# A routed expert layer whose last tiles have 384 rows instead of 512, 17 of them instead of 14

### Which function is being tuned?

```python
h = relu(x @ Wr1.T + br1)
score = h @ Wr2.T + br2
_, idx = top_k(score, 2)
mask = (one_hot(idx, 8) > 0).any(axis=-2)
w = softmax(where(mask, score, -inf), axis=-1)
out = zeros_like(x)
for e in range(8):
    mid = relu(x @ W1[e].T + b1[e])            # 192 -> 768
    ye = mid @ W2[e].T + b2[e]                 # 768 -> 192
    out = out + w[..., e:e + 1] * ye
```

### What does the change do?

Tiles from number 42 on have RT = 384 rows (RJ = 3 blocks of 128) in place of 512 (TJ = 4). The kernel needs REST = 17 of them, by the same rule, so the number of tiles goes from 56 to 59 and the number of 128-row blocks from 224 to 219. All counts of blocks on semaphores go through `blocks_until`. Each tile still loads the weights of its expert. The plan divides by 384 with two more VectorE operations, and the list of spare rows is made from three groups of tokens instead of four.

```diff
-NT = (2 * ROWS_ALL + EXPERTS * (T - 1)) // T
+RJ = 3
+RT = RJ * P
 FULL = (2 * ROWS_ALL - EXPERTS * (T - 1) + T - 1) // T
+REST = (2 * ROWS_ALL - FULL * T + EXPERTS * (RT - 1)) // RT
+NT = FULL + REST
-REST = NT - FULL
-SPARE_GROUPS = 2 * T // GT
+SPARE_GROUPS = (2 * RT + GT - 1) // GT
...
+        def blocks(i):
+            return TJ if i < FULL else RJ
+        def width(n):
+            return P * blocks(n // FCH)
+        def blocks_until(i):
+            return TJ * min(i, FULL) + RJ * max(i - FULL, 0)
+        def rows_t(i):
+            flat = xT[i % DEEP][:].rearrange("p b n -> p (b n)")[:, 0:3 * P * blocks(i)]
+            return flat.rearrange("p (b n) -> p b n", b=3)
...
-                sp.dma_start_transpose(xT[q][:].bitcast(U16), slots[bass.ds(at, T), 0:XROW]).then_inc(xT_in[q], 16)
+                sp.dma_start_transpose(rows_t(i).bitcast(U16), slots[bass.ds(at, P * blocks(i)), 0:XROW]
+                                       ).then_inc(xT_in[q], 16)
                 wait(sp, gate_step, gate_steps(i - DEEP + 1))
-                wait(sp, added, 16 * TJ * (i - DEEP + 1))
+                wait(sp, added, 16 * blocks_until(i - DEEP + 1))
...
-                o = mid_bank[n % MID_PS][:]
+                o = mid_bank[n % MID_PS][:, 0:width(n)]
...
-                for j in range(TJ):
+                for j in range(blocks(i)):
                     cols = slice(j * P, (j + 1) * P)
                     o = y_bank[j // 2][:, j % 2, 0:DIM]
...
-                    step(nc.vector.tensor_scalar(tiles_i[:], waiting[:], float(T - 1), None, ALU.add))
+                    step(nc.vector.tensor_scalar(tiles_i[:], waiting[:], float(RT - 1), None, ALU.add))
                     dve.wait_ge(plan, 4)
-                    step(nc.vector.tensor_scalar(tiles_s[:], tiles_i[:], 9, None, ALU.arith_shift_right))
+                    step(nc.vector.tensor_scalar(blocks_i[:], tiles_i[:], 7, None, ALU.arith_shift_right))
                     dve.wait_ge(plan, 5)
+                    step(nc.vector.tensor_scalar(parts_i[:], blocks_i[:], 171.0, None, ALU.mult))
+                    dve.wait_ge(plan, 6)
+                    step(nc.vector.tensor_scalar(tiles_s[:], parts_i[:], 9, None, ALU.arith_shift_right))
...
-                wait(dve, added, 16 * TJ * (i - 1))
-                for j in (2, 3):
+                wait(dve, added, 16 * blocks_until(i - 1))
+                for j in range(2, blocks(i)):
...
-                    pool.wait_ge(evicted, TJ * (i + 1))
+                    pool.wait_ge(evicted, blocks_until(i + 1))
                     pool.wait_ge(gate_step, gate_steps(i + 1))
-                    wait(pool, added, 16 * TJ * i)
-                    for j in range(TJ):
+                    wait(pool, added, 16 * blocks_until(i))
+                    for j in range(blocks(i)):
```

More of the change, by code:

```diff
@@ L1368, in expert_phase @@
         tiles_i = sb("tiles_i", [P, EXPERTS], I32)
+        blocks_i = sb("blocks_i", [P, EXPERTS], I32)
+        parts_i = sb("parts_i", [P, EXPERTS], I32)
         tiles_s = sb("tiles_s", [P, EXPERTS], I32)
@@ L1371, in expert_phase @@
         tile_no = sb("tile_no", [P, REST])
-        row_no = sb("row_no", [P, TJ])
+        row_no = sb("row_no", [P, RJ])
         lane_no = sb("lane_no", [P, P])
@@ L1382, in expert_phase @@
         lane = sb("lane", [P, SPARE_TILES, EXPERTS])
[L1383 to L1387, removed]
+        in_column = sb("in_column", [P, SPARE_TILES, EXPERTS, RJ])
+        listed = sb("listed", [P, SPARE_TILES, EXPERTS, RJ], F16)
+        other_row = sb("other_row", [P, EXPERTS, RJ])
+        past_other = sb("past_other", [P, REST, RJ, EXPERTS])
+        other_f = sb("other_f", [P, REST, RJ])
         is_free = sb("is_free", [P, REST])
-        spread = sb("spread", [P, REST, TJ])
-        harmless = sb("harmless", [P, REST, TJ])
+        spread = sb("spread", [P, REST, RJ])
+        harmless = sb("harmless", [P, REST, RJ])
         past = sb("past", [P, REST, EXPERTS])
@@ L1405, in expert_phase @@
         high_row = sb("high_row", [P, REST])
[L1406 to L1411, removed]
+        above = sb("above", [P, REST, RJ])
+        below = sb("below", [P, REST, RJ])
+        valid = sb("valid", [P, REST, RJ])
+        keep = sb("keep", [P, REST, RJ], I32)
+        unused = sb("unused", [P, REST, RJ])
+        instead = sb("instead", [P, REST, RJ], I32)
         wst = [sb(f"wst{i}", [P, 2, PACK], BF16) for i in range(DEEP)]
@@ L1431, in expert_phase @@
         score_ps = small_bank[:, 0:GTILES * EXPERTS].rearrange("p (j e) -> p j e", j=GTILES)
-        spare_ps = small_bank[:, 384:384 + EXPERTS * TJ].rearrange("p (e j) -> p e j", e=EXPERTS)
+        spare_ps = small_bank[:, 384:384 + EXPERTS * RJ].rearrange("p (e j) -> p e j", e=EXPERTS)
         place_ps = small_bank[:, 256:256 + 3 * EXPERTS].rearrange("p (j e) -> p j e", j=3)
@@ L1474, in expert_phase @@
         PICK = 10
-        TILES_KNOWN = 25
+        TILES_KNOWN = 27
         LISTED = 6
         LIST_AT = 2 * COMPUTE
-        PLAN = 39
+        PLAN = 41
         SENT = 16 * 2 * GTILES
@@ L1508, in load_tile @@
                 e = sp.value_load(expert_i[0:1, i:i + 1], min_val=0, max_val=EXPERTS - 1)
-                at = sp.value_load(base_i[0:1, i:i + 1], min_val=0, max_val=EXPERTS * CAP - T)
+                at = sp.value_load(base_i[0:1, i:i + 1], min_val=0, max_val=EXPERTS * CAP - P * blocks(i))
                 wait(sp, used, FCH * (i - DEEP + 1))
@@ L1519, in load_tile @@
                     sp.wait_ge(sent[last % RING], SENT * (last // RING + 1))
-                sp.dma_start_transpose(xT[q][:].bitcast(U16), slots[bass.ds(at, T), 0:XROW]).then_inc(xT_in[q], 16)
+                sp.dma_start_transpose(rows_t(i).bitcast(U16), slots[bass.ds(at, P * blocks(i)), 0:XROW]
+                                       ).then_inc(xT_in[q], 16)
                 wait(sp, gate_step, gate_steps(i - DEEP + 1))
-                wait(sp, added, 16 * TJ * (i - DEEP + 1))
-                sp.dma_start(tail[q][:], slots[bass.ds(at, T), XROW:XROW + TAIL].rearrange("(j p) c -> p j c", p=P)
+                wait(sp, added, 16 * blocks_until(i - DEEP + 1))
+                sp.dma_start(tail[q][:, 0:blocks(i)],
+                             slots[bass.ds(at, P * blocks(i)), XROW:XROW + TAIL].rearrange("(j p) c -> p j c", p=P)
                              ).then_inc(tail_in[q], 16)
@@ L1531, in _ @@
                     load_tile(it - SELECT)
-            sp.wait_ge(added, 16 * TJ * NT)
+            sp.wait_ge(added, 16 * blocks_until(NT))
         @block.tensor
@@ L1597, in hidden @@
                 wait(pe, ml_ready, n - MID_PS + 1)
-                o = mid_bank[n % MID_PS][:]
+                o = mid_bank[n % MID_PS][:, 0:width(n)]
+                x = rows_t(i)
                 def w(b, k=P):
@@ L1602, in w @@
                     return wst[q][0:k, c // PCHUNKS, at:at + P].bitcast(F16)
[L1603 to L1606, removed]
+                nc.tensor.matmul(o, w(0), x[:, 0, :], start=True, stop=False)
+                nc.tensor.matmul(o, w(1), x[:, 1, :], start=False, stop=False)
+                nc.tensor.matmul(o, w(2), x[:, 2, :], start=False, stop=False)
+                nc.tensor.matmul(o, w(3), x[:, 0, :], start=False, stop=False)
                 if c == 0:
                     pe.wait_ge(xe_ready, i + 1)
-                nc.tensor.matmul(o, w(4, HI + 3), xe[q][:], start=False, stop=True).then_inc(mid_ready, 1)
+                nc.tensor.matmul(o, w(4, HI + 3), xe[q][:, 0:width(n)], start=False, stop=True).then_inc(mid_ready, 1)
             def project(n):
@@ L1615, in project @@
                 if c == 0:
-                    wait(pe, evicted, TJ * i)
+                    wait(pe, evicted, blocks_until(i))
                 at = W1_COLS + (c % PCHUNKS) * DIM
@@ L1751, in place_others @@
             def place_others(part):
-                shape = [P, SPARE_TILES, EXPERTS, TJ]
+                shape = [P, SPARE_TILES, EXPERTS, RJ]
                 if part == 0:
@@ L1765, in place_others @@
                     nc.vector.tensor_tensor(in_column[:], column[:].unsqueeze(3).to_broadcast(shape),
-                                            tile_no[:, 0:TJ].unsqueeze(1).unsqueeze(1).to_broadcast(shape),
+                                            tile_no[:, 0:RJ].unsqueeze(1).unsqueeze(1).to_broadcast(shape),
                                             ALU.is_equal).then_inc(listed_ready, 1)
@@ L1820, in plan_rest @@
                     dve.wait_ge(plan, 3)
-                    step(nc.vector.tensor_scalar(tiles_i[:], waiting[:], float(T - 1), None, ALU.add))
+                    step(nc.vector.tensor_scalar(tiles_i[:], waiting[:], float(RT - 1), None, ALU.add))
                     dve.wait_ge(plan, 4)
-                    step(nc.vector.tensor_scalar(tiles_s[:], tiles_i[:], 9, None, ALU.arith_shift_right))
+                    step(nc.vector.tensor_scalar(blocks_i[:], tiles_i[:], 7, None, ALU.arith_shift_right))
```

(75 more changed lines are left out.)

### Where does the old version spend its time?

How to read it: one execution, slowest core, us unless ns; L and a number is a source line. 1 busy time by engine, 2 the same in 40 slices (tenths; PEclk the granted TensorE clock), 3 DMA queues, 4 the chain that set the end, 5 groups by cost and what they waited for, 6 DMA issues and landing times. The chain is left out here.

```text
span 2057.4 us, 54475 instructions
## 1 busy us (share of the span) xinstructions
PE 1851.4 (90%) x18013; PEld 1383.3 (67%) x18013; DVE 1457.2 (71%) x4506; ACT 1288.0 (63%) x2661; POOL 1141.4 (55%) x1070
## 2 busy tenths in 40 slices
PE   4978989898889988988898479999999999999996
PEld 3656666666666666766676357777777777767775
DVE  4768898889888888889887355566555566574442
ACT  4757888888888888888887434444444444433332
POOL 5334555555555645464642366666666666664444
PEclk8879999999999999999997659999999999999998
DMA  4576565656565656565654257888888788789885
GB/s 153 159 209 188 182 184 179 193 183 192 172 197 185 204 159 194 178 204 166 197 158 139 83 166 181 210 196 197 209 195 210 192 201 208 184 204 188 186 189 79
DMA packets 362520, 373.10 MB, mean 181 GB/s; under 512 B 144516, under 2 KB 326080, under 8 KB 358272
## 3 DMA queue, kind: packets, MB, share of 16 engines
q1 hardware_dynamic: 320704, 329.03, 54.7%
q0 software_dynamic: 41664, 42.12, 12.1%
HBM read 223.20 MB, written 125.83 MB: 170 GB/s over the span
## 5 line engine op out<-in xcount | busy, mean ns | idle before, releaser
L1910 DVE SCALAR_TENSOR_TENSOR ml<-mid_bank,mh 128x512 bf16<-128x512 f32 x336 | 232.0, 691 | 326.5 <-ACT mh L2008 322.6
L2008 ACT ACTIVATE mh<-mid_bank 128x512 bf16<-128x512 f32 x336 | 200.7, 597 | 414.5 <-PE mid_bank L1609 414.5
L862 DVE TENSOR_REDUCE row_max<-s_bank 98x2 f32<-98x392 f32 x768 | 394.1, 554 | 56.1 <-PE s_bank L638 53.8
L1059 ACT ACTIVATE probs<-t_bank 98x392 f32<-98x392 f32 x768 | 340.5, 500 | 108.4 <-PE t_bank L654 104.2
L2084 POOL DMA_INDIRECT out_rows<-y_out,tail x168 | 267.2, 1591 | 160.1 <-DVE y_out L1944 113.7
L1623 PE MATMUL y_bank<-wst,mh 128*128 128x192 bf16 x1344 | 330.1, 246 | 0.8 <-DVE y_out L1944 0.8
L1626 PE MATMUL y_bank<-wst,ml 128*128 128x192 bf16 x1344 | 330.2, 246 | 0.0
L1625 PE MATMUL y_bank<-wst,mh 128*128 128x192 bf16 x1344 | 329.9, 245 | 0.0
L638 PE MATMUL s_bank<-k_stack,q_stack 96*98 96x196 f16 x1536 | 235.4, 261 | 57.5 <-DVE row_max L862 43.7
L1235 POOL TENSOR_TENSOR x_lo<-x_buf,x_hi 128x588 f16<-128x588 f32 x128 | 170.7, 1345 | 176.4 <-DVE x_b L927 81.0
L654 PE MATMUL t_bank<-q_stack,k_stack 104*98 104x196 f16 x1536 | 226.8, 261 | 38.3 <-ACT probs L1059 35.1
(11 more groups left out here) (257 smaller groups left out, 4485.2 us busy)
## 6 DMA issues: line engine op xcount, KB each, us to landing
wst<-packed SPq DMA_DIRECT2D x56, 1584.0 KB, 8.3
x_buf<-in_x_t SPq DMA_DIRECT2D x32, 1176.0 KB, 7.8
q_stack<-stack_parts SPq DMA_DIRECT2D x288, 98.0 KB, 2.6
k_stack<-stack_parts SPq DMA_DIRECT2D x288, 98.0 KB, 2.6
stack_parts<-qk_hi SPq DMA_DIRECT2D x32, 588.0 KB, 2.9
stack_parts<-qk_lo SPq DMA_DIRECT2D x32, 588.0 KB, 3.1
out_rows<-h_buf SPq DMA_DIRECT2D x32, 294.0 KB
h_in<-out_rows SPq DMA_DIRECT2D x32, 294.0 KB
```

Source lines behind the costliest of these rows:

```text
L862: nc.vector.reduce_max(row_max[st.odd][:, :, hh:hh + 1], s_bank[hh % 2][0:HALF, :, 0:TOKENS], AX.X).then_inc(max_ready, 1)
L1059: nc.scalar.activation(probs[st.odd][:, hh], t_bank[hh % 2][0:HALF, :, 0:TOKENS], ACT.Exp).then_inc(probs_ready, 1)
L1910: nc.vector.scalar_tensor_tensor(ml[n % MID][:], mid_bank[n % MID_PS][:], 0.0, mh[n % MID][:], ALU.max, ALU.subtract).then_inc(ml_ready, 1)
L2008: nc.scalar.activation(mh[n % MID][:], mid_bank[n % MID_PS][:], ACT.Relu).then_inc(mh_ready, 1)
```

### How long did it take before?

| | before |
|---|---|
| median of 3 executions | 2068.12 us (2062.88 to 2070.94) |
| the profiled execution's own time | 2059.11 us |
| its span | 2057.4 us |
| PE (TensorE) busy | 1851.4 us, 90% |
| DVE (VectorE) busy | 1457.2 us, 71% |
| ACT (ScalarE) busy | 1288.0 us, 63% |
| POOL (GpSimd) busy | 1141.4 us, 55% |
| DMA, mean over the span | 181 GB/s |
| granted clock of TensorE, mean | 0.951 |

### What did the forecast say?

The prediction took GpSimd's adds, each tile waiting for the last to land, to bound the final tiles: 14 x 11.2 + 3 x 8.5 = 182 us against 174, 8 us more, so 2076 us, range 2062 to 2092.

### Did it help?

The edit cost 0.58% of the run time.

| | before | after |
|---|---|---|
| median | 2067.21 us (32 executions, 2057.82 to 2073.37) | 2080.26 us (32 executions, 2069.14 to 2085.58) |
| ratio | | 1.0058, 95% interval 1.0046 to 1.0070 |
| the profiled execution's own time | 2059.11 us | 2087.07 us |
| its span | 2057.4 us | 2085.3 us |
| first add of a last-kind tile, from the start of the span | 1880.4 us | 1886.2 us |

The change costs 13 us by the medians. The two profiled executions lie 28 us apart, as one is 8 us under its median and the other 7 us over; 6 us of the 28 had come about before the first add of a changed tile. The periods and landings in the table are means, worked out from the starts of the adds on GpSimd in both traces; for a landing, 0.7 us of start is taken off. Read from the two chains directly, where they go through the adds, a landing comes to 6.6 us before and 7.6 after, the same difference.

What follows compares the result with a forecast made beforehand.

Steps and rivals of the forecast that it cites:

- the outcome that had 0.43: Whole kernel: slower by over 0.5%, given a chance of 0.43.
- 174 to 182: End of the kernel, last tiles: about 11 x 13.06 + 3 x 10 us before, 14 x 11.2 + 3 x 8.5 after.
- TensorE gains, 12.8 to about 9.6 us a tile: TensorE, last tiles: 22,464 columns streamed a tile for 29,952, so about 9.6 us a tile for 12.77.
- the sum of TensorE's time: TensorE, all last tiles: 17 x 9.6 is 163 us, for 179 before.
- The adds set the pace, and each tile pays a start and a landing: GpSimd's adds, last tiles: 0.71 us start, 1.85 a block and one landing make 11.2 us, above TensorE's 9.6.
- The landing stays at 6.8 us, "no shorter": Last add of a tile, issue to landing: 6.8 us as before, with weights still 1,584 KB a tile.
- the 11.2 forecast: GpSimd's adds, a three-block tile: 0.71 + 2 x 1.85 + 6.8 = 11.2 us, for 13.06 with four blocks.
- The rival, a lighter DMA load, a landing of about 5 us and 2060 us: Last tiles: less-loaded DMA engines shorten the landing, TensorE's 9.6 us set the pace, 8 us less; no own chance given.

### Why was the prediction right in direction, and where it was short?

The kernel became 13.05 us slower (2067.21 to 2080.26 us, ratio 1.0058, interval 1.0046 to 1.0070). The forecast was 2076 us, 8 us slower, in a range of 2062 to 2092; the largest single chance, 0.50, had gone to less than half a per cent, and the time came just outside that, in the outcome that had 0.43. That it lies only 4 us from 2076 may in part be luck: in the traces the stretch from the first changed add on became 22 us longer (177.0 to 199.1), where the forecast had 8 (174 to 182).

The main cause: a tile may not be added to the output before the adds of the tile before have landed, and that landing costs no less for three blocks of 128 rows than for four. With three, a tile takes 0.7 us to start, 3.7 us to issue and 7.7 us to land, 12.15 us, against 9.87 us that TensorE needs; with four it was 13 us against 12.77. Seventeen such turns are longer than fourteen. When the adds of neighbouring tiles went to separate arrays, all else the same, the kernel took 2047.80 us with 9.87 us a tile, where the changed kernel would have taken about 2076 on that chip (2064.03 us for the kernel before, times the ratio; an estimate). The wait hurts only because the landing is long, and the landing is long because the next tile's load runs beside it: with the wait kept and that load moved to another moment, the changed kernel took 2048.09 us.

- **TensorE gains, 12.8 to about 9.6 us a tile.** Right in kind. It needs 9.87 us, 0.3 more than the ratio of its columns says. With only an eighth of the weights loaded for these tiles, 384 rows took 2046.40 us and 512 rows 2060.88: 14.5 us for the smaller tiles, where the sum of TensorE's time had said 16.
- **The adds set the pace, and each tile pays a start and a landing.** Right. In the middle stretch TensorE went from 100% busy to 86%, while the chain of waits ran on through landings and issues for nearly every tile. In one tile it went through TensorE, which waited 2.87 us for transposed rows that came behind the weights, and the next adds started as soon behind a landing as elsewhere. TensorE waited for its rows in 11 tiles, 19.1 us in all, which the prediction had not seen; it was a result of the slow adds and not the pace, as with the adds apart TensorE was busy for 118.81 of 120 us.
- **The landing stays at 6.8 us, "no shorter".** This is the step that was mis-sized. It was taken from the kernel before and held fixed, though the same sentence named what would lengthen it, adds that come closer behind the load. It measured 7.7 us in the profiled execution. The last add goes out 2.6 us behind the weights instead of 4.4. A tile took 12.15 us for the 11.2 forecast, and 14 tiles x 0.95 us make 13 us more in that trace than the sum had. By the medians the change costs only 5 us more than forecast. The profiled execution of the changed kernel was 7 us over its median, so in the median part of that is missing; which part can't be told.
- **What a landing consists of.** With an eighth of the weights loaded it takes 3.3 to 3.6 us and with all of them 7.7, so over half of it comes from the load beside it. The Trainium skill, page "DMA: Bandwidth & Descriptors", section "Queues, rings and completion order", says that each DMA engine takes turns between the queue rows for which it has work, packet by packet. The trace agrees as far as it goes: beside the load of SyncE's queue the adds landed about 4 us later. It doesn't show the turns themselves. With two thirds of the transposed rows left out the landing was 7.0 us and the time 2068.18 us, against an estimated 2076, so the weights weigh more than the rows.
- **The rival, a lighter DMA load, a landing of about 5 us and 2060 us.** It didn't happen, but not for lack of DMA capacity. The DMA share did fall, to 0.83 in the changed kernel, and the landing grew all the same; the share rose to 0.96 and 0.99 in the kernels that moved the same bytes at TensorE's pace. What wasn't seen in the prediction is why the load always meets the adds: SyncE's queue waits for the same landing before it loads a tile's tail (its token numbers and gates), and the weights stand behind that tail in the queue. Each landing thus starts the next adds and the next load within 2.5 us of each other. With five tail buffers for three, which ends that wait, the changed kernel took 2048.09 us, 18 us less than the kernel before on the same chip (ratio 0.9917, 0.9886 to 0.9948). With the weights held until the last add of a tile was issued it took 2058.82 us (0.9967, 0.9946 to 0.9987), and in the one of its executions that was profiled, at 2047.22 us, no add waited for a landing once the tiles had settled at 9.86 us.

So the smaller tiles save what they were counted to save, some 15 us, and lose about 28: the one wait, that the adds of a tile follow the landing of the last, multiplied by 17 and made longer by a load that starts on the same event. The 28 us are the difference between the kernel with the adds apart and the estimate of 2076 us for the changed kernel on that chip.

Open is how the spread of the single executions arises (2069 to 2086 us after, 2058 to 2073 before). The slower ones also have the lower mean clock of TensorE, from 0.953 at 2069.14 us to 0.940 at 2085.58; which of the two brings the other isn't shown.

### What carries over to other kernels?

Before making a unit of work smaller, list what each unit pays whatever its size, above all a wait for its own transfer to land, and compare start + issues + landing with the new, smaller compute time; here 12.15 us stood against 9.87. A landing isn't a constant: ask which event starts the loads that it shares the DMA engines with, and if it is the same landing, give the loads another trigger (two more small buffers brought 2048 us here, for an estimated 2078 without them). When a profile names an engine as the releaser, count which instance it was: two waits that are released by one event look like a chain.

### What did the runs show of the hardware that was not expected?

An accumulating indirect DMA of 128 rows of 768 bytes landed 3.3 to 3.6 us after its issue began with no load or only an eighth of the weights in flight, 6.7 us in the mean when issued 4.4 us behind a load of 1,584 KB, and 7.7 us when issued 2.6 us behind it. The same bytes a tile fitted into 9.87 us at 215 to 224 GB/s as soon as load and adds were no longer released together, where the changed kernel moved 186.

TensorE's granted clock fell after some of its waits for rows. Two stretches of the changed kernel, columns as in the earlier trace rows, in the second of which TensorE had just waited 2.87 us:

```profile
1910.00:1919.00 9.00, 8.90 (x80) 6.84 (x79) 3.63 (x9) 3.32 (x9) 4.67 (x3) 1.00 0.99 219
...
1923.00:1928.00 5.00, 5.00 (x25) 3.29 (x23) 0.87 (x3) 0.98 (x2) 4.39 (x3) 0.50 0.64 134
```

The granted clock was 0.50 there, the lower of the two levels (1.2 GHz), and 0.94 over the whole middle stretch, where the kernel before had 1.00. Not every wait did this: behind one of 2.35 us, which ended at 2031.60, the granted clock from 2028 to 2044 was 1.00 throughout. Since the adds set the pace, this cost little in all: only the one tile whose rows came 2.87 us late had TensorE in the chain.
